# Own tiles' transformed parts kept in DRAM and brought back by transposing DMAs; output stored from ScalarE's queue

**Profiler page.** One profiled execution on the slowest core, in us unless ns is written; L12 is line 12 of the kernel. 1 busy time (PEld: TensorE's weight loads), 2 busy tenths in 40 slices (PEclk: granted clock), 3 DMA queues, 4 the chain that ended last, 5 costly groups with the idle time before them and its releaser, 6 DMA issues.

```text
span 815.1 us, 17084 instructions; the slowest of 8 cores (805.4 to 815.1 us)
## 1 busy us (share of the span) xinstructions
PE 680.9 (84%) x7021; PEld 605.9 (74%) x7021; DVE 604.7 (74%) x1255; ACT 417.9 (51%) x750; POOL 122.1 (15%) x101
## 2 busy tenths in 40 slices
PE   2589999999999999845857897978897789788675
PEld 2579999999999999845746786955695568567621
DVE  0458888787878888979678578599569867995950
ACT  5866767676766716036012375246624562574133
POOL 0502332415050505630020000000000000000000
PEclk9699999999999999957988998999999899999955
DMA  8983928274554155022450045019803880382025
GB/s 264 343 270 112 281 57 254 84 230 110 203 153 159 54 195 98 2 78 59 103 131 0 1 159 190 1 55 283 280 5 94 255 272 2 127 274 105 1 111 199
DMA packets 32560, 115.24 MB, mean 141 GB/s; under 512 B 3476, under 2 KB 9060, under 8 KB 32100
## 3 DMA queue, kind: packets, MB, share of 16 engines
q1 hardware_dynamic: 31394, 112.50, 44.0%
q10 hardware_dynamic: 1090, 1.65, 0.7%
HBM read 88.95 MB, written 25.20 MB: 140 GB/s over the span
## 4 chain that ended last, share of the span: by engine, by line
PE 24%; DVE 22%; DMA 4%; issue 3%; ACT 3%; ACTq 0%; SPq 0%; DVEq 0%
PE ps L859 8%; DVE big L1089 8%; DVE high_low L1054 6%; PE ps L876 6%; PE ps L841 3%; PE ps L812 3%; DVE big L911 3%; DMA big<-x_patch 2%; ACT big L747 2%; PE ps L817 1%; DVE cent L1057 1%; DVE big L1098 1%; DMA little<-x_patch 1%; PE ps L783 1%; ACT high_low L727 1%
## 5 line engine op out<-in xcount | busy, mean ns | idle before, releaser
L387 PE MATMUL ps<-little,big 128*128 128x128 f32 x1504 | 175.8, 278 | 4.8 <-DVE high_low L513 3.6
L387 PEld LDWEIGHTS ps<-little,big 128*128 128x128 f32 x1504 | 172.3, 194 | 6.1 <-issue 5.6
L324 ACT ACTIVATE high_low<-ps 128x504 f16<-128x504 f32 x188 | 106.5, 593 | 86.3 <-PE ps L441 58.3
L859 PE MATMUL ps<-region,high_low 128*128 128x192 f16 x1280 | 112.7, 251 | 19.7 <-DVE high_low L1054 13.7
L859 PEld LDWEIGHTS ps<-region,high_low 128*128 128x128 f16 x1280 | 108.7, 100 | 25.6 <-DVE high_low L1054 16.6
L518 DVE SCALAR_TENSOR_TENSOR high_low<-high_low,ps 128x504 f16<-128x504 f16 x188 | 125.3, 669 | 0.0
L360 POOL TENSOR_SCALAR region<-high_low 128x504 f16<-128x504 f16 x64 | 92.1, 1468 | 137.4 <-ACT high_low L324 137.4
L433 PE MATMUL ps<-high_low 128*128 128x192 f16 x512 | 106.6, 246 | 3.3 <-DVE high_low L518 1.5
L435 PE MATMUL ps<-high_low 128*128 128x192 f16 x512 | 106.6, 247 | 0.0
L304 ACT ACTIVATE little<-big 128x1024 f16<-128x1024 f32 x96 | 100.8, 1051 | 9.8 <-DMA big<-x_gram 9.4
L1089 DVE STREAM_TRANSPOSE big<-big 128x1024 f32<-128x1024 f32 x48 | 105.2, 2223 | 0.2
(11 more groups left out here) (181 smaller groups left out, 917.7 us busy)
## 6 DMA issues: line engine op xcount, KB each, us to landing
big<-x_gram SPq DMA_DIRECT2D x96, 512.0 KB, 5.5
out<-big SPq DMA_DIRECT2D x48, 512.0 KB, 4.3
big<-x_patch SPq DMA_DIRECT2D x21, 768.0 KB, 8.1
little<-x_patch SPq DMA_DIRECT2D x11, 768.0 KB, 7.2
big<-by_frequency SPq DMA_DIRECT2D x1, 3840.0 KB, 16.2
big<-filter_rows SPq DMA_DIRECT2D x3, 768.0 KB, 5.8
big<-by_frequency SPq DMA_DIRECT2D x2, 960.0 KB, 11.7
big<-filter_rows SPq DMA_DIRECT2D x1, 1536.0 KB, 8.9
```

The costliest lines, as they stand in the source:

```text
L324: act.activation(high[:, 1:, first:first + CHB], psD[b % 4].rearrange("p (q a s) -> p s (q a)", a=2, s=SLOTS)[:, 1:, :], ACT.Copy, scale=f ...
L387: mm = pe.matmul(psD[b % 4][:, P * q:P * (q + 1)], xring[:, i % XRING, 4 * (b % 2) + q, :], fwd_sb[:] if n < UNSCALED else fwd_scale[:, t ...
L859: mm = pe.matmul(psM[i % 4][:, CH * j:CH * j + CH], xs[:, s, :], wt, start=(n == 0), stop=(n == len(todo) - 1))
```

**Timings so far.**

- time, median of 3 runs: 817.57 us (817.5 to 821.08)
- profiled execution: 816.98 us, span of the slowest core 815.1 us
- TensorE busy: 680.9 us (84%)
- VectorE busy: 604.7 us (74%)
- ScalarE busy: 417.9 us (51%)
- DMA: 115.24 MB, mean 141 GB/s

**Task.**

```python
def _L0_conv_ref(x, w_proj, fft_filter):
    y = jnp.einsum('oc,bchw->bohw', w_proj, x)
    ...
    yp = y.reshape(b, c, H // P, P, W // P, P).transpose(0, 1, 2, 4, 3, 5)
    f = jnp.fft.rfft2(yp.astype(jnp.float32))
    f = f * fft_filter
    yp = jnp.fft.irfft2(f, s=(P, P))
    ...
x = x + _L0_conv_ref(_gn(x), L0_conv_w_proj, L0_conv_fft_filter)     # x: (4, 192, 256, 256) f32
x = x + _L1_conv_ref(_gn(x), L1_conv_w_proj, L1_conv_fft_filter)
```

**Modification.** The split parts of the 4 own tiles are written to a DRAM tensor `kept` in the first stage, 6.3 MB a tile, and the last stage reads them back with `dma_start_transpose`, which puts channels on partitions: 16 transfers of 1.5 MB. The second load of pixels, the second forward transform and its splitting are gone, and so is `x_patch` from the loads. `high_low` is laid out by slot, with high and low side by side. `W` has five pieces per frequency, the fifth made by two VectorE operations at the end of the middle stage. Mixing is done in halves of 32 slots with three half buffers, ScalarE empties all of the mix's PSUM banks, VectorE only transposes, the inverse has two sets of four PSUM banks, and ScalarE issues the stores of the output. The first load ring has 20 slots, not 21.

```diff
-XRING = 21
+XRING = 20
...
+LOADS = 4
+LOAD = SLOTS // LOADS
+GROUP = 2 * CH // P
+HALVES = 3
+WTILES = 5
...
-        high_low = sb("high_low", [P, 2, SLOTS, CH], F16)
+        high_low = sb("high_low", [P, SLOTS, 2, CH], F16)
...
+        kept = nc.dram_tensor("kept", (OWN, P, SLOTS * 2 * CH), F16)
...
+        hl = flat16.rearrange("p (s x n) -> p s x n", s=SLOTS, x=GROUP)
+        mixed = big[:, 0:HALVES * BLOCK * CH].rearrange("p (h s c) -> p h s c", h=HALVES, c=CH)
+        oring = [v.rearrange("p (q n) -> p q n", n=P)
+                 for v in (big[:, HALVES * BLOCK * CH:HALVES * BLOCK * CH + WIDE * P], wts[:].rearrange("p i r c -> p (i r c)"))]
...
+                    t, last = divmod(i - XRING + 1, CHUNKS)
+                    if last == 0 and 1 <= t <= OWN:
+
+                        sp.wait_ge(dc_low, t)
+                        sp.dma_start(kept.ap()[t - 1], flat16).then_inc(stored, 16)
...
                         if b == 0 and t:
                             act.wait_ge(gram_ready, t * ENTRIES)
+                            if t <= OWN:
+                                act.wait_ge(stored, 16 * t)
...
+        def phases():
+
+            yield "mix", 0, 0
+            yield "mix", 0, 1
+            for t in range(OWN):
+                if t + 1 < OWN:
+                    yield "mix", t + 1, 0
+                yield "invert", t, 0
+                if t + 1 < OWN:
+                    yield "mix", t + 1, 1
+
+        def half_of(t, c):
+            return mixed[:, (2 * t + c) % HALVES]
...
+                def load(t, c):
+
+                    cols = slice(2 * CH * LOAD * c, 2 * CH * LOAD * (c + 1))
+                    sp.dma_start_transpose(hl[:, LOAD * c:LOAD * (c + 1)].rearrange("p s x n -> p (s x) n"),
+                                           kept.ap()[t, :, cols]).then_inc(hl_in[c], 16)
+                for c in range(LOADS // 2):
+                    load(0, c)
...
-                load_part(sp, 2)
-
-                for kind, t, i in steps():
-                    if kind == "piece" and i % 3 == 2 and t * PARTS + i // 3 + XIN < OWN * PARTS:
-                        n = t * PARTS + i // 3
-                        sp.wait_ge(fwd_ready, 3 * n + 3)
-                        load_part(sp, n + XIN)
-                    if kind == "unit":
-                        m = t * WIDES + i
-                        sp.wait_ge(o_done, 2 * m + 2)
-                        for j in range(2):
-                            sp.dma_start(out[t, 2 * i + j], oring[:, m % ORING, CPAIRS * j:CPAIRS * (j + 1), :]).then_inc(o_out[m % ORING], 16)
+                for c in range(LOADS // 2, LOADS):
+                    load(0, c)
+
+                for kind, t, h in phases():
+                    if kind == "mix" and t + 1 < OWN:
+                        for c in range(LOADS // 2 * h, LOADS // 2 * (h + 1)):
+                            sp.wait_ge(mix_ready, UNITS * t + UNITS // LOADS * (c + 1))
+                            load(t + 1, c)
...
+                def leave(t, c):
+                    half = half_of(t, c)
+                    for i in range(HALF_UNITS):
+                        n = UNITS * t + HALF_UNITS * c + i
+                        act.wait_ge(mix_ready, n + 1)
+                        act.copy(half[:, UNIT * i:UNIT * (i + 1), :].rearrange("p s c -> p (s c)"), psM[n % 4]).then_inc(mix_left, 1)
...
+                        first = 4 * (m % 2) + 2 * h
+                        src = ps[:, first:first + 2, :].rearrange("p r (n q) -> p q r n", q=WIDE)
+                        dst = oring[m % ORING][:, :, HALF * h:HALF * h + HALF].rearrange("p q (r n) -> p q r n", r=2)
+                        act.activation(dst, src, ACT.Copy, scale=FIN[:, t:t + 1]).then_inc(o_done, 1)
+                    act.wait_ge(o_done, 2 * m + 2)
+                    for j in range(2):
+                        act.dma_start(out[t, 2 * u + j],
+                                      oring[m % ORING][:, CPAIRS * j:CPAIRS * (j + 1), :]).then_inc(o_out[m % ORING], 16)
...
+                def mix(t, c):
+                    for i in range(HALF_UNITS):
+                        v = HALF_UNITS * c + i
+                        n = UNITS * t + v
+                        if v % (UNITS // LOADS) == 0:
+                            pe.wait_ge(hl_in[v // (UNITS // LOADS)], 16 * (t + 1))
+                        if n >= 4:
+                            pe.wait_ge(mix_left, n - 3)
+                        if t and c and i == 0:
+
+                            pe.wait_ge(o_done, 2 * WIDES * t)
                         for j in range(UNIT):
                             s = UNIT * v + j
                             k = FREQ_OF[s]
-                            todo = [(hiA, W[:, k, 0, 0, :]), (hiA, W[:, k, 1, 0, :]), (loA, W[:, k, 0, 0, :]),
-                                    (hlB, W[:, k, 0, 1, :]), (hlB, W[:, k, 1, 1, :])]
-                            for n, (xs, wt) in enumerate(todo):
-                                mm = pe.matmul(psM[i % 4][:, CH * j:CH * j + CH], xs[:, s, :], wt,
-                                               start=(n == 0), stop=(n == len(todo) - 1))
+                            dst = psM[n % 4][:, CH * j:CH * j + CH]
+                            if s == 0:
+                                row = slice(BLOCK * t, BLOCK * t + 1)
+                                pe.matmul(dst, ones[row, :], bias_row[row, :], start=True, stop=False, tile_position=(BLOCK * t, 0))
+                            for w, x in enumerate((0, 0, 1, 1, 2)):
+                                mm = pe.matmul(dst, hl[:, s, x, :], W[:, k, w, :], start=(w == 0 and s > 0), stop=(w == WTILES - 1))
                         mm.then_inc(mix_ready, 1)
...
+                def invert(t):
+                    two = [half_of(t, c) for c in range(2)]
+                    for u in range(WIDES):
+                        m = t * WIDES + u
+                        if u % 2 == 0:
+                            pe.wait_ge(turned, BLOCKS * (2 * t + 1) + u + 2)
+                        if u == 1:
+
+                            pe.wait_ge(mix_left, min(UNITS * (t + 1) + HALF_UNITS, MIXES))
+                        for c in range(2):
+                            for a in range(2):
+                                for r in range(ROWS):
+                                    if m >= 2 and c == 0 and a == 0:
+                                        pe.wait_ge(o_done, 2 * (m - 2) + r // 2 + 1)
...
+                dve.wait_ge(w_high, GROUPS_K)
+                dve.tensor_scalar(W[0:CB, :, 4, :], W[CB:P, :, 0, :], 0.5, None, ALU.mult).then_inc(w_turned, 1)
+                dve.tensor_copy(W[CB:P, :, 4, :], W[0:CB, :, 2, :]).then_inc(w_turned, 1)
...
+                def turn(t, c):
+
+                    dve.wait_ge(mix_left, UNITS * t + HALF_UNITS * (c + 1))
+                    half = half_of(t, c)
+                    for j in range(BLOCKS // 2):
                         for b in (j, j + BLOCKS // 2):
-                            turn(1, b, turned_last)
+                            v = half[:, :, BLOCK * b:BLOCK * b + BLOCK].rearrange("p s c -> p c s")
+                            dve.transpose(v, v).then_inc(turned, 1)
+
+                for kind, t, h in phases():
+                    if kind == "mix":
+                        turn(t, h)
```

More of the change, by code:

```diff
@@ L121, in build @@
         (U1, MEAN1, V1, M1, R1, ACC) = (pair(i) for i in range(14, 20))
[L123 removed]
+        FIN = small[:, 40:40 + OWN]
         bound = small[:, 46:55]
[L125 removed]
+        (R0H, R1H, WSCALE, VS) = (pair(i) for i in range(28, 32))
+        means3 = small[:, 64:70].rearrange("p (m r) -> p m r", r=2)
         fwd_in, const_in, cleared = sem("fwd_in"), sem("const_in"), sem("cleared")
@@ L228, in build @@
[L228 to L240, removed]
+        tscale = sb("tscale", [P, TILES, 4])
@@ L461, in make_scale @@
                     dve.wait_ge(root_done, t + 1)
-                    s, neg, inverse, unscale = (tscale[:, t % 3, j:j + 1] for j in range(4))
+                    s, neg, inverse, unscale = (tscale[:, t, j:j + 1] for j in range(4))
                     r = root[:, t % 2:t % 2 + 1]
@@ L500, in _ @@
                 for t in range(TILES):
-                    _, neg, inverse, unscale = (tscale[:, t % 3, j:j + 1] for j in range(4))
+                    _, neg, inverse, unscale = (tscale[:, t, j:j + 1] for j in range(4))
                     for b in range(BANKS):
@@ L582, in _ @@
                 dve.sem_inc(var0_made, 1)
-        psF = [ps[:, 4 + i, :] for i in range(4)]
-        PIECES = 3 * PARTS
+        means_put = sem("means_put")
         FIRST_SHARED = (FREQS - SHARED) // 2
@@ L605, in build @@
         ps_gv, ps_row = psm[:, 2:4], ps[:, 6, 0:CD]
-        ps_carried = ps[:, 5, 0:4].rearrange("p (r m) -> p m r", m=2)
+        ps_carried = ps[:, 5, 0:6].rearrange("p (r m) -> p m r", m=3)
         ps_gm1, ps_gv1 = psm[:, 8:10], psm[:, 10:12]
-        ps_bias = ps[:, 5, 8:8 + CH]
+        ps_bias = ps[0:1, 5, 8:8 + CH]
```

(112 more changed lines are left out.)

208 lines of the change are left out of this document (54 added, 154 removed).

**Effect.** The kernel now needs 4.8% less time.

The changed kernel takes 781.34 us (median, 776.57 to 793.67) against 818.29 us before: ratio 0.9523, 95% interval 0.9449 to 0.9597, so 4.8% faster.

The account below looks back on a forecast made before the run. DMA was to limit the last stage, at 50 us a tile: 473 plus 10 (fifth piece), 27 (mix), 150 (three tiles) and 34 (end) gave 694; 10 for first-stage stores and 1 between span and time made 705 us, range 660 to 790.

Parts of the forecast that it names:

- the first tile's mix: Last stage, before the three further tiles: 320 matmuls, at 15.86 us for 190, take 27 us.
- The stores in the first stage: First stage: four 6.3 MB stores, 21 us each at about 300 GB/s, against about 20 us of moments; 10 us added in all.
- The last stage loses its forward transform: Last stage: the second forward transform and splitting go, its first 31 us (473 to 504) and a share of every tile's 79.
- Transposing loads at about 200 GB/s: Last stage: transposing loads assumed slower than plain ones, about 200 GB/s against 292, so some 50 us a tile.
- Three tiles of the last stage at 50 us each: Last stage: DMA, moving 12.6 MB a tile, is the limit; three tiles at 50 us make 150.
- The fifth piece of `W`: After `W` is done at 473 us: its fifth piece adds about 10 us, bounded at 17.
- The last inverse and store: End of kernel: six inverse units of up to 4.85 us at a low clock and the last store take 34 us.
- The rival, transposing loads at 70 GB/s: After the middle stage: 22 MB take 315 us, stores add 85, kernel near 910 us; chance of slower by over 0.5% 0.13.

**Why the prediction was right in its direction and wrong in its size.**

The prediction was faster by 113 us, 705 us; measured were 781.34 us against 818.29, ratio 0.9523 (0.9449 to 0.9597), a gain of 37 us, a third of it, and inside the range given (660 to 790). On the slowest core the span was to be 704 us and was 783.1. Of these 79 us, 43 were lost before the first tile's mix, which began at 536.1 us and not at 493, nearly all of them in the first stage; 35 were lost in the three tiles after it. The main cause is the first: the stores of the kept parts.

**The stores in the first stage, predicted at 10 us in all: wrong, and the main miss.** With them the stage grew by 46.6 us, 40.4 of which came back when the stores were halved: the stage ended at 354.1 us before and at 400.7 after (medians over the cores). The prediction compared a store of 21 us at 300 GB/s with about 20 us of moments and called the rest small. But before, the DMA engines were idle for only some 12 us of the moments (102 to 114 us): the loads before them run into their start, and the next ones begin before their end.

After the change, on the slowest core the moments of a tile run from 109 to 127 us; the store is issued at 110.6 and lands 22.6 us later, at 133, as the engines move 7.7 MB in these 24 us, loads among them, and not its 6.3 alone. The loss has two parts, a stop of TensorE and a lower clock. In the 150 us from 110 on, six cores were idle for 20 to 25 us at a clock of 0.91 to 0.93; cores 4 and 5 for 12 to 14 us at 0.79; before, all were idle for 1.4 us at most, at 1.00. On the six cores the clock fell only after a stop, and the stop is the larger part. On cores 4 and 5 it fell already while TensorE was busy, which no run explains, and there the clock is the larger part: on the slowest core a matmul took 102 ns of busy time on average, where it had taken 85. A tile with a store took 46 to 52 us where it had taken 37 to 40.

That the stores' traffic is the cause was shown from three sides. With three of the four stores left out the stage ended at 374.1 us, with the clock at 1.00 after the one that was left. With stores of half the size, which land before the next tile's loads start, it ended at 360.3 us, the clock stayed at 1.00 and the kernel took 737.8 us, ratio 0.901 (0.8981 to 0.904). And with three stores replaced by the same traffic from a buffer nobody needs, so that no engine waits for it before the stage's end, it ended at 399.7 us: the wait moved to the next tile's loads. So it isn't ScalarE's wait as such but the time of the DMA engines: with a load and a store a tile, 12.6 MB, they would have to move 330 GB/s in 38 us; they moved 249 to 264 over this stage, and 321 from 110 to 133 us on the slowest core, when their share was 1.00. The same traffic from another queue gave 396.8 us. The 6.2 us that stay with half stores are the bound on what the new layout and the shorter load ring cost. Whether the engines themselves or the memory that all eight cores write at once sets their rate, no run separates.

**The last stage loses its forward transform: right.** The first one (31 us) and a part of every tile's went away. From the end of the middle stage's matrices (about 473 us before, 526 after) to the last inverse matmul, 331 us became about 230.

**Transposing loads at about 200 GB/s, an assumption: right, going by their issue.** One of 1.57 MB kept SyncE for 7.6 us (median), 208 GB/s; from issue to landing it took 11.4 us. They are dear for the engines: 101,844 packets under 512 B after, 3,284 with plain loads, and a DMA share of 0.78 to 0.87 at 177 to 197 GB/s from 530 to 750 us, where plain loads show 0.53 to 0.58 at 201 to 212 GB/s. With plain loads in their place the last stage was 21 us shorter, the kernel 760.1 us. The Trainium skill, "Advanced Engine Details and Errata", section "X-Bar Transpose (TRN2)", holds that transpose DMAs are as fast as regular ones; here they landed in 11.4 us, plain ones in 7.9, and the measurement decides. The 261 GB/s that the Trainium skill, "DMA: Bandwidth & Descriptors", section "Latency and other measured facts", gives for a transpose with a strided middle dimension is nearer to the 208.

**Three tiles of the last stage at 50 us each: too small, the second miss.** By the prediction's own rates, 6.3 MB at 200 GB/s and as much at 292, a tile is 53 us, not 50. After the first tile's mix (29 us against 27 predicted) the slowest core needed 185 us to the last mix matmul (536.1 to 750.4, less the 29), 62 a tile, the median core 58; with plain loads the median core needed 52. The prediction took the loads and stores as one stream at the limit of the DMA engines. But the waits show a chain of output buffer, ScalarE, TensorE: there are only two output buffers, whose stores share the engines with the transposing loads. On the slowest core ScalarE waited 39.3 and 16.2 us for the two, once 16.6 us at a time, and TensorE then stood for 20.9 us. The transposing of the loads is worth 21 us of this stage, by the run with plain ones; what the two buffers are worth is not shown, as no run had more.

**The fifth piece of `W`, 10 us with a bound of 17: too dear, and the term right by luck.** The two operations took 1.86 us each, 3.7 in all. The prediction priced them by an operation with two inputs, one of them in PSUM (669 ns for 504). But from the first norm's root to TensorE's next work after the matrices it took 119.6 us before and 129.2 after, 9.6 us more. The last matmul of the matrices came 2.5 us later (119.4 to 121.9 us after the root; why is open). From it to the first mix passed 7.4 us, the 3.7 among them; before, the 31 us of forward transform lay there.

**The last inverse and store, 34 us: right,** it took 33 us from the last mix matmul to the end on the slowest core (750.4 to 783.1).

**The slowest core.** The metric is the slowest core, and the spans spread from 759.9 to 783.1 us, where they had spread from 805.4 to 815.1. The middle of the cores gained 45 us (812 to 767), the slowest 32. The prediction had one core in mind. Cores 4 and 5 had clock 0.79 from 110 to 260 us, the others 0.91 to 0.93. It is not fixed to these two: with the same traffic issued from ScalarE's queue all eight cores had 0.91 to 0.93 there. Why a pair of cores gets less is open. The profiled runs of all changed kernels spread more than that of the one before, 12 to 29 us against 10; what sets the spread no run isolates.

**The rival, transposing loads at 70 GB/s and a kernel of 910 us,** did not come true. The move of the output to ScalarE's queue was not priced, and no gain of it is seen: stored from SyncE's queue the kernel took 771.85 us, ratio 0.9399 (0.9308 to 0.9489), not slower.

**What to carry to other kernels.**

Before a store is put into an idle stretch of the DMA engines, compare its landing time and the backlog at its start with the length of that stretch, and the bytes of the whole period with what the engines have moved; a store of 6.3 MB that outlasted it by some 10 us cost about 12 us a tile here, in stops of a full TensorE and in its clock, and half of the bytes at most 1.6 a tile. If a wait for a transfer looks like the cause, put the same traffic where nobody waits for it: if the time stays, it is the engines' time and another queue or buffer won't help. On several cores, reckon with the slowest: here it gained 32 us where the middle of the cores gained 45.

**What the runs showed of the hardware.**

- A transposing load took more of the DMA engines than a plain one of the same bytes: landing 11.4 against 7.9 us for 1.57 MB (median), issue 7.6 us of SyncE against 0.32; DMA share 0.78 to 0.87 against 0.53 to 0.58 from 530 to 750 us.
- A VectorE operation with one f16 input and an f16 output, both in SBUF, wrote 6,528 elements per partition in 1.86 us, 3.5 per ns, against 504 in 669 ns, 0.75 per ns, with a second input in PSUM. The Trainium skill, "Advanced Engine Details and Errata", section "VectorE Performance Modes", names modes of two and four elements a cycle for 16-bit operands in SBUF; the first figure, 4.7 times the second, agrees with the fastest.

```profile
L1032 DVE TENSOR_SCALAR region<-region 64x6528 f16<-64x6528 f16 x1 | 1.9, 1855 | 0.0
```

- The granted clock of TensorE from 110 to 260 us was 1.00 on all cores before, with three of the stores left out and with half ones, and 0.79 to 0.93 with full ones. On six cores it stayed at 1.00 while TensorE was busy, also under a DMA share of 1.06 to 1.36 (core 0, 114 to 126 us), and fell to 0.50 only after TensorE had stood still. On cores 4 and 5 it fell from 1.00 to 0.81 while TensorE was busy without a break, under shares of 0.94 to 1.11. So full DMA engines alone do not lower it; what lowered it on these two no run shows.
